# A CIN recommender on 8 cores: the first block is placed and taken through layer 0 in two halves, and its items are reordered

**Profile.** The page is one execution under the profiler, slowest core; times in us unless marked ns, Lnnn a source line. Parts: engine busy times, 40 slices in busy tenths (PEclk is TensorE's granted clock), DMA queues, the critical chain, the costliest instruction groups (busy, mean ns, idle before and its releaser), DMA issues.

```text
span 279.1 us, 2780 instructions; the slowest of 8 cores (275.7 to 279.1 us)
## 1 busy us (share of the span) xinstructions
PE 257.4 (92%) x862; PEld 158.3 (57%) x862; DVE 223.0 (80%) x210; ACT 198.1 (71%) x257; POOL 215.7 (77%) x133
## 2 busy tenths in 40 slices
PE   0899498999999999999999999999999999998996
PEld 0343264567546655666466655665567546754674
DVE  0435857998989988998899889988998899958900
ACT  2332954999399948996699849984998499919523
POOL 4875598699889988999899989998899149932900
PEclk9999889999999999999999999999999999999999
DMA  6939279559704960398019920891169720000000
GB/s 140 266 64 220 52 183 204 113 96 264 148 16 105 247 146 7 60 257 188 10 20 232 219 46 16 225 237 32 20 175 221 174 78 0 2 0 1 0 0 2
DMA packets 14113, 31.31 MB, mean 112 GB/s; under 512 B 3377, under 2 KB 9090, under 8 KB 12050
## 3 DMA queue, kind: packets, MB, share of 16 engines
q1 hardware_dynamic: 9266, 27.88, 43.8%
q10 hardware_dynamic: 2784, 2.72, 3.6%
q0 software_dynamic: 2048, 0.53, 2.0%
HBM read 30.36 MB, written 0.75 MB: 111 GB/s over the span
## 4 chain that ended last, share of the span: by engine, by line
DVE 32%; PE 26%; ACT 16%; issue 14%; DMA 6%; POOL 6%; SPq 0%; DVEq 0%
DVE z_cut L727 10%; ACT z_hi L603 8%; DVE psum L727 7%; PE psum L431 6%; PE psum L437 6%; PE psum L448 6%; POOL emb L355 6%; DVE z_lo_D L735 5%; PE psum L438 5%; DVE z L694 5%; DMA emb<-table,index_sb 3%; DVE cin L740 3%; ACT psum L524 2%; DVE zsq_cut L700 2%; DMA x<-x_rows 2%
## 5 line engine op out<-in xcount | busy, mean ns | idle before, releaser
L366 POOL TENSOR_TENSOR z_lo_P<-z_cut,z_hi 128x1024 fp32r<-128x1024 f32 x64 | 152.3, 2407 | 31.0 <-ACT z_hi L603 27.0
L437 PE MATMUL psum<-z_hi,w_hi 128*128 128x512 f32 x192 | 81.7, 425 | 10.9 <-ACT z_hi L603 9.2
L524 ACT ACTIVATE psum<-psum,bias_sb 32x512 f32<-32x512 f32 (+1 forms) x96 | 62.1, 647 | 40.5 <-issue 23.7
L727 DVE TENSOR_TENSOR z_cut<-xrep,psum 128x1024 f32<-128x1024 f32 x64 | 76.3, 1214 | 4.1 <-ACT psum L524 4.1
L438 PE MATMUL psum<-z_hi,w_lo 128*128 128x512 f32 x192 | 76.7, 400 | 0.0
L355 POOL DMA_INDIRECT emb<-table,index_sb x64 | 62.9, 983 | 15.9 <-issue 14.9
L603 ACT ACTIVATE z_hi<-z_cut 128x1024 fp32r<-128x1024 f32 x64 | 66.7, 1055 | 3.0 <-DVE z_cut L727 2.3
L431 PE MATMUL psum<-z_whole,w_full 128*128 128x512 f32 x128 | 60.2, 592 | 0.3 <-DVE z_whole L727 0.3
L437 PEld LDWEIGHTS psum<-z_hi,w_hi 128*128 128x128 f32 x192 | 36.4, 189 | 38.6 <-ACT z_hi L603 24.4
L727 DVE TENSOR_TENSOR z_whole<-xrep,psum 128x1024 f32<-128x1024 f32 x32 | 38.9, 1215 | 14.0 <-issue 8.0
L448 PE MATMUL psum<-z_lo_P,w_hi 128*128 128x512 f32 x128 | 46.4, 443 | 0.0
(11 more groups left out here) (55 smaller groups left out, 115.8 us busy)
## 6 DMA issues: line engine op xcount, KB each, us to landing
xrep<-x_rows SPq DMA_DIRECT2D x64, 256.0 KB
z<-x_rows SPq DMA_DIRECT2D x14, 512.0 KB, 7.3
x<-x_rows SPq DMA_DIRECT2D x7, 256.0 KB, 5.6
xrep<-w_cut ACTq DMA_DIRECT2D x2, 768.0 KB
emb<-table,index_sb POOLq DMA_INDIRECT x64
w_full<-w_whole ACTq DMA_DIRECT2D x1, 512.0 KB
x_rows<-emb SPq DMA_DIRECT2D x8, 64.0 KB, 1.6
wt_sb<-wt SPq DMA_DIRECT2D x2, 256.0 KB, 13.2
```

The lines of the kernel that those rows point to most:

```text
L366: pool.tensor_tensor(z_lo["P"][:, slot(b, it, "P", LOW_RING["P"]), :, :], z_cut[:, slot(b, it, "P", CUT_RING), :, :], z_hi[:, slot(b, it, ...
L437: pe.matmul(acc, w_hi[:, w, m, :], z_hi[:, z, m, :], start=(first and m == 0), stop=False)
L524: return act.activation(out_, in_, ACT.Relu, bias=b)
L727: dve.tensor_tensor(z, xrep[:, b % 2, 2 * (p % MATES):2 * (p % MATES) + 2, :], h.unsqueeze(1).broadcast_to([P, 2, TOK]), ALU.mult).then_in ...
```

**Starting point.**

| what | value |
|---|---|
| time before, three runs | 284.1 us median (280.85 to 285.2) |
| profiled execution, its own time | 281.37 us |
| its span, slowest of 8 cores (core 1) | 279.1 us; the cores lie between 275.7 and 279.1 |
| busy share on core 1 | PE 92%, DVE 80%, POOL 77%, ACT 71% |
| granted TensorE clock, core means | 0.988 to 1.000 |
| HBM read and written | 31.11 MB by core 1 |

**Computes.**

```python
e = stack([tbl_f[ids[:, f]] for f in range(32)], axis=1)        # (2048, 32 fields, 16)
def cin(x):                                                    # three layers, 128 outputs each
    x0 = h = x; xs = []
    for i in range(3):
        z = (x0[:, :, None, :] * h[:, None, :, :]).reshape(B, F * G, E)
        y = relu(einsum('oc,bce->boe', W[i], z) + b[i][None, :, None])
        keep, h = (y[:, :64], y[:, 64:]) if i < 2 else (y, y)
        xs.append(keep)
    return sum(concatenate(xs, axis=1), axis=2)
t = concatenate([cin(e), dense_ctx], axis=1)
y = relu(relu(t @ W_top1 + b_top1) @ W_top2 + b_top2) @ W_top3
```

**Patch.** The eight gathers of block 0 count on two semaphores, four gathers each; casting, spreading, placing, squares, products and layer 0 are done once for each half of the columns (256 of 512). Placed tiles move to other PSUM banks. `xrep` of block 0 comes in four steps of four transfers of 128 KB, where it came in two steps of four of 256 KB; the items of layer 1 in block 0 follow the order p = 0, 1, 4, 5, 2, 3, 6, 7. Their kinds go from PPDPPFDF to FFDFPPDF. Six items rather than four have whole weights in SBUF, so `w_full` grows from 512 to 768 KB. All four turned copies of `h` in block 0 are made ahead of item 0; the cast of the first weights moves behind the first half on ScalarE, and the low part of the second weights moves from VectorE to GpSimd, behind the gathers of block 1. The warming matmuls ahead of the placing go from 8 to 4. TensorE waits for the cut weights at the first cut item, not ahead of item 0. Blocks 1 to 7 keep their order and kinds.

```diff
+PARTS = 2
+PART = WIDE // PARTS
...
+FIRST_ITEMS = [(1, p) for g in range(LOADS) for p in range(PAIRS) if p % MATES // (MATES // LOADS) == g] + ITEMS[PAIRS:]
...
-KIND = ["PPDPPFDF" + "FPPDPPDF"] * STEPS
+KIND = ["FFDFPPDF" + "FPPDPPDF"] + ["PPDPPFDF" + "FPPDPPDF"] * (STEPS - 1)
 ALL = tuple(range(N_ITEMS))
 
 
+def item(b, it):
+
...
-WHOLE = tuple(it for it in ALL if any(of_kind(b, it, "F") for b in range(STEPS)))
-CUT = tuple(it for it in ALL if any(of_kind(b, it, "DP") for b in range(STEPS)))
+WHOLE = tuple(i for i in ITEMS if any(item(b, it) == i and of_kind(b, it, "F") for b in range(STEPS) for it in ALL))
+CUT = tuple(i for i in ITEMS if any(item(b, it) == i and of_kind(b, it, "DP") for b in range(STEPS) for it in ALL))
...
+ACT_FIRST_TURN = (-1, -1, -1, -1)
...
-WARM = 8
+WARM = 4
...
-        z0_placed = [psum[:, bank, :] for bank in (6, 7, 1, 2)]
+        x4_placed_psum = [psum[:, bank, 0:GROUPS * PART].rearrange("p (r t) -> p r t", r=GROUPS) for bank in (5, 1)]
+        z0_placed = [[psum[:, bank, :].rearrange("p (j r t) -> p j r t", j=2, r=GROUPS) for bank in banks]
+                     for banks in ((6, 7), (2, 3))]
...
-                sp.wait_ge(gathered[n], 16 * GATHERS)
+                if n:
+                    sp.wait_ge(gathered[n], 16 * GATHERS)
+                else:
+                    for part in range(PARTS):
+                        sp.wait_ge(gathered_first[part], 16 * GATHERS // PARTS)
                 sp.dma_start(x_rows[n, 0:FIELDS, :].rearrange("f (r t) -> (f r) t", r=GROUPS), emb[:, n, :]
                              ).then_inc(x_stored[n], 16)
...
                 if n == 1:
-                    sp.wait_ge(zsq_ready, 1)
-                    sp.wait_ge(z0_ready, KT0 - 1)
+                    sp.wait_ge(zsq_ready, PARTS)
+                    sp.wait_ge(z0_ready, 2 * PARTS)
                 else:
-                    sp.wait_ge(x4_ready, n)
+                    sp.wait_ge(x4_ready, n - 1 + PARTS)
                 sp.dma_start(x4[:, :], x_rows[n, 0:FIELDS, :].unsqueeze(1).broadcast_to([FIELDS, PER, TOK])
                              ).then_inc(x4_loaded, 16)
...
+
+            def load_rep_first(k):
+
+                for q in range(QUADS):
+                    first = q * TILES + 2 * k
+                    fields = x_rows[0, first:first + 2, :].rearrange("(o k) t -> o (k t)", o=1)
+                    sp.dma_start(xrep[q * QUAD:(q + 1) * QUAD, 0, 2 * k:2 * k + 2, :].rearrange("p k t -> p (k t)"),
+                                 fields.broadcast_to([QUAD, 2 * TOK])).then_inc(rep_first[k], 16)
...
             store_x(0)
             sp.wait_ge(x_stored[0], 16)
-            for g in range(LOADS):
-                load_rep(0, g)
+            for k in range(MATES):
+                load_rep_first(k)
             store_x(1)
             load_x4(1)
             load_z0(1)
 
...
-                ).then_inc(gathered[n], 16)
+                ).then_inc(gathered[n] if n else gathered_first[c * PARTS // GATHERS], 16)
...
             for n in range(2):
                 for c in range(GATHERS):
                     gather(n, c)
+            part = w_parts[1]
+            pool.wait_ge(w_hi_ready, 2)
+            pool.tensor_tensor(w_lo[:, part, :, :], w_staged[:, part, :, :], w_hi[:, part, :, :].bitcast(F32),
+                               ALU.subtract).then_inc(w_lo_ready[1], 1)
             for b in range(STEPS):
...
-            def place_fields():
-
-                tiles = [(x4_psum, 0)] + [(bank, 1 + j) for j, bank in enumerate(z0_placed)]
-                pe.wait_ge(select_ready, 1)
-                pe.wait_ge(spread_ready, 1)
-                for bank, s in tiles[0:2]:
-                    pe.matmul(bank, select[:, s, :], spread_hi, start=True, stop=False)
-                pe.wait_ge(spread_ready, 2)
-                for bank, s in tiles[0:2]:
-                    mm = pe.matmul(bank, select[:, s, :], spread_lo, start=False, stop=True)
-                    mm.then_inc(tile_placed if s else x4_placed, 1)
-                for bank, s in tiles[2:]:
-                    pe.matmul(bank, select[:, s, :], spread_hi, start=True, stop=False)
-                    pe.matmul(bank, select[:, s, :], spread_lo, start=False, stop=True).then_inc(tile_placed, 1)
+            def place_fields(part):
+
+                tiles = [(x4_placed_psum[part], 0)] + [(z0_placed[part][j // 2][:, j % 2, :, :], 1 + j) for j in range(KT0 - 1)]
+                rows_hi, rows_lo = of_part(spread_hi, part), of_part(spread_lo, part)
+                if not part:
+                    pe.wait_ge(select_ready, 1)
+                pe.wait_ge(spread_ready, 2 * part + 1)
+                for bank, s in (tiles[0], tiles[1], tiles[3]):
+                    pe.matmul(bank, select[:, s, :], rows_hi, start=True, stop=False)
+                pe.wait_ge(spread_ready, 2 * part + 2)
+                for bank, s in (tiles[0], tiles[1], tiles[3]):
+                    mm = pe.matmul(bank, select[:, s, :], rows_lo, start=False, stop=True)
+                    if not s:
+                        mm.then_inc(x4_placed, 1)
+                for bank, s in (tiles[2], tiles[4]):
+                    pe.matmul(bank, select[:, s, :], rows_hi, start=True, stop=False)
+                    pe.matmul(bank, select[:, s, :], rows_lo, start=False, stop=True).then_inc(tile_placed, 1)
+
+            def layer0_first(part):
+
+                for j in range(KT0 - 1):
+                    if j % 2 == 0:
+                        pe.wait_ge(z0_ready, 2 * part + j // 2 + 1)
+                    mm = pe.matmul(of_part(acc0, part), w0_sb[:, j, :], of_part(z0[:, j, :], part),
+                                   start=(j == 0), stop=(j == KT0 - 2))
+                    if j == SQ_AFTER:
+                        pe.wait_ge(w_sq_ready, 1)
+                        pe.wait_ge(sq_cut, part + 1)
+                        pe.matmul(of_part(acc0, part), w_sq[:, :], of_part(zsq_cut[:, :], part), start=False, stop=False)
+                if part == PARTS - 1:
+                    mm.then_inc(l0_done, 1)
...
+                if b == 0 and not of_kind(b, it, "F"):
+                    pe.wait_ge(w_hi_ready, layer)
+                    pe.wait_ge(w_lo_ready[layer - 1], 1)
...
-            place_fields()
-            layer0(0)
+            for part in range(PARTS):
+                place_fields(part)
+                layer0_first(part)
             for _ in range(WARM_GAP):
 
                 pe.matmul(acc2, w0_sb[:, 0, :], w0_sb[:, 0:4, :].rearrange("p k c -> p (k c)"), start=True, stop=True)
             pe.wait_ge(w_whole_loaded, 16)
-            pe.wait_ge(w_hi_ready, 2)
...
-            def cut_rows():
-
-                act.wait_ge(gathered[0], 16 * GATHERS)
-                act.activation(emb_hi, emb[:, 0, :], ACT.Copy).then_inc(emb_cut, 1)
-                act.wait_ge(x4_placed, 1)
-                act.activation(x4[:, :], x4_psum, ACT.Copy).then_inc(x4_ready, 1)
+            def cut_rows(part):
+
+                act.wait_ge(gathered_first[part], 16 * GATHERS // PARTS)
+                cols = slice(part * PART, (part + 1) * PART)
+                act.activation(emb_hi[:, cols], emb[:, 0, cols], ACT.Copy).then_inc(emb_cut, 1)
+
+            def take_first(part):
+
+                act.wait_ge(x4_placed, part + 1)
+                act.activation(of_part(x4[:, :], part), x4_placed_psum[part], ACT.Copy).then_inc(x4_ready, 1)
+                act.wait_ge(x4_ready, part + 1)
+                act.activation(of_part(zsq_cut[:, :], part), of_part(x4[:, :], part), ACT.Square)
+                act.activation(x4_placed_psum[part], of_part(x4[:, :], part), ACT.Square).then_inc(zsq_ready, 1)
...
             act.wait_ge(w0_loaded, 32)
             act.activation(w_sq[:, :], w0_sb[:, KT0 - 1, :], ACT.Copy).then_inc(w_sq_hi_ready, 1)
+            cut_rows(0)
+            take_first(0)
             act.wait_ge(w_loaded[0], 16)
             act.activation(w_hi[:, w_parts[0], :, :], w_staged[:, w_parts[0], :, :], ACT.Copy).then_inc(w_hi_ready, 1)
-            cut_rows()
-            take_squares(0)
+            cut_rows(1)
+            take_first(1)
             act.wait_ge(w_loaded[1], 16)
             act.activation(w_hi[:, w_parts[1], :, :], w_staged[:, w_parts[1], :, :], ACT.Copy).then_inc(w_hi_ready, 1)
             begin_layer0()
             for b in range(STEPS):
-                for q in range(ACT_TURN.count(-1)):
+                turn = ACT_TURN if b else ACT_FIRST_TURN
+                for q in range(turn.count(-1)):
                     turn_h0(b, q)
                 for it in ALL:
                     if of_kind(b, it, "DP"):
                         high_part(b, it)
-                    if it in ACT_TURN:
-                        turn_h0(b, ACT_TURN.index(it))
+                    if it in turn:
+                        turn_h0(b, turn.index(it))
...
+            def spread_rows(part):
+
```

(120 more changed lines are left out.)

3 lines of the change are left out of this document (1 added, 2 removed).

**Forecast.** It took only block 0's own chain to bound the opening, then block 1's x4, which starts no earlier; the opening's gain turns into waits, small terms leave about -1 us: 283.0 us, range 279.8 to 285.6.

**Outcome.** The kernel now needs 0.72% more time.

The changed kernel takes 284.31 us (median of 22 runs), the kernel before 281.76 us (median of 22). The ratio is 1.0072, with an interval from 1.004 to 1.0104: some 2 us slower (0.0072 of 281.76), not 1 us faster. Ten runs of the changed kernel lay between 292 and 296 us, at a lower granted clock on two or more cores; every ratio in this document leaves such runs out, and where no ratio is given too few others were left. The other runs of the changed kernel lie close together, 283.68 to 284.42 us; those of the kernel before spread from 280.27 to 285.45 us.

What follows compares the result with a forecast made beforehand.

Steps and rivals of the forecast that it cites:

- Up to item 4 that is 3 to 4 us: Block 0's opening: an earlier item 0 plus VectorE's vanished wait for xrep were to gain 3 to 4 us by item 4.
- an earlier item 0: Block 0, layer 1: item 0 was to start near 22 to 23 us instead of 25.14.
- a wait that goes: VectorE's 2.27 us wait at 29.76 for the second half of xrep was to vanish, items 2 and 3 using landed tiles.
- From the second cast to layer 0's output: Block 0's second half: cast, spreads, placing, copy, products and last matmuls were to take about 5 us.
- The gain turns into longer waits: Block 1's squares and layer 1's last casts: 3 us gained ahead was to become longer waits, since x4 lands no earlier.
- The two small terms: Block 1: gathers up to 2 us sooner from finer xrep; against it, a 1.05 us cast behind the squares and 256 KB more.
- The named risk: Block 1's gathers: smaller xrep transfers and larger w_full hold them up, x4 lands 2 us later, giving 286 us.

**Why the prediction was wrong in its direction, and where it held.**

The main cause of the slower time: on the four cores of one die TensorE's signal that the second half is placed reaches the engine that waits for it 6 to 7 us after the matmuls were started, at 26.4 to 27.4 us, and the split puts a copy, squares, products and a half of layer 0 behind that signal. Layer 0's output of block 0 then starts at 31.7 to 32.7 us (23.8 to 27.6 before on the same cores), block 1's squares at 40.2 to 41.2 (35.5 to 38.9), and the spans are 281.1 to 282.2 us (275.7 to 279.1). On three cores of the other die, where the signal comes in time, the spans are 277.0 to 277.8 us, little more than before (276.7 to 276.9).

With the split alone undone, and all the rest of the change kept, the late copy was gone: in a run in which that die kept a clock of 0.98 to 1.00 its spans were 276.3 to 279.1 us, where no run of the changed kernel has one under 280.5. That is one run of four cores, and two cores of another (277.4 and 277.7); no ratio could be taken.

- **"Up to item 4 that is 3 to 4 us" gained failed; it is the step that turned the sign.** It added up durations of instructions and took every hand-over between engines for prompt. (Its own terms, 2 to 3 us for an earlier item 0 and 2.27 for a wait that goes, would even add to more than 4.) The profile before had the warning: on cores 1 and 3 layer 0's output started at 27.34 and 27.55, not at 23.8, though TensorE's last matmul ended at about 24.6 on core 1. ScalarE of core 1, TensorE of core 1 and ScalarE of core 3 in the kernel before ("remote" says that no record shows what ended the wait):

```profile
27.34 2.66 ACT L524 ACTIVATE psum<-psum,bias_sb 64x512 f32<-64x512 f32 x4 [4.96 <-remote]
...
23.61 1.02 PE L413 MATMUL psum<-z,w_sb 128*128 128x512 f32 x2
...
27.55 2.65 ACT L524 ACTIVATE psum<-psum,bias_sb 64x512 f32<-64x512 f32 x4 [5.28 <-remote]
```

  The forecast left those two cores out and computed from core 0. Before, nothing but the output itself stood behind a late signal; with the split, an engine waits for TensorE a second time just as that stretch begins, and 5.3 us of work come after it, part of them at half of TensorE's clock.
- **On the die with prompt signals the opening was mis-sized too.** From the second cast to layer 0's output I expected 5 us, and it took 5.2 (18.38 to 23.60 on core 5). But that cast did not start at 15.8: it stood behind the first half's work and the cast of the weights (17.01 to 18.48) on ScalarE. The first four gathers landed at 14.05 us, only 1.7 ahead of the store that waits for all eight. The output came at 23.60 instead of 23.94: a gain of 0.3 us, not 3. The other term, VectorE's wait for the second half of xrep, held: on core 5 it fell from 2.63 to 0.71 us, and VectorE came to the third item at 28.02 instead of 30.27.
- **"The gain turns into longer waits" held.** On cores 5 to 7 ScalarE waits 2.16 to 3.34 us for block 1's x4 (1.03 to 1.68 before) and the spans do not shrink. The other way round, with block 0 taken in one part, core 5 had layer 0's output 3.5 us later than before and no longer span, 276.8 us. So the squares of block 1 start at the later of two times: when x4 has landed, 34.6 to 36.4 us on these cores, or 8.5 us after layer 0's output (31.95 to 40.46 on core 0). A lateness of 3 us is hidden by the first; one of 8 us, as here, is not: the squares come 4.9 us later on core 0 than before, and its span is 5.6 us longer.
- **The two small terms cancelled where they can be seen.** The forecast had x4 land up to 2 us sooner, against a cast of 1.05 us more behind the squares. On cores 5 and 7 the squares did start 1.8 and 1.2 us sooner, and the spans were 0.1 us longer: on core 5 TensorE now stood idle 2.38 us until 37.11 and 0.83 until 39.12 for casts of ScalarE, where it had no such wait between 34.8 and 38.6 us before. On core 6 x4 came 0.6 us later.
- **The named risk was another one.** As the strongest way to a slower time, 286 us, I named finer transfers and a larger w_full that delay x4. With the finer transfers alone on the kernel before, the ratio was 1.002 (0.9973 to 1.0068), with the larger w_full alone 0.9966 (0.9917 to 1.0015). One core of the changed kernel does look like it: on core 4 x4 landed at 39.28 us and the span is 281.2. But core 1 of the kernel before had its squares as late as 38.86, so this is no mark of the change.

What the runs exclude as the cause of the late signal, each time with ScalarE idle over 7 us on the affected die: these cores' transfers of xrep (with none issued before 26.79 us the copy came at 26.33), the number of weight packets (384 in place of 2304: 26.55), the size of w_full and the kinds of the first items (26.17), and ScalarE's order (26.17). With the second half's work given to VectorE, it is VectorE that waits, until 25.98, and the kernel took 285.94 us. That what comes from TensorE is late, and not the engine that waits for it, is shown; why it is late is not. Since the ends of matmuls are modelled in the record, it is also open whether TensorE's result itself comes late or only its signal.

**What to carry to other kernels.**

Before you split a hand-over in two to start earlier, look at every core's timeline for releases that come late, "remote" above all, and price the new hand-over at what the worst core shows, with all the work behind it. An opening may be shortened only down to the next wait that doesn't move; find that wait (here block 1's x4, at 34.6 to 36.4 us), since up to it lateness is as free as earliness is worthless. Ask also when the first half's input really lands and whether the in-order engine is free for the second.

**What the runs showed of the hardware.**

- One die of a chip can have a stretch in which signals come late. Most late releases came at 26 to 28.5 us whatever the kernel did (one came at 21.3), on cores 0 to 3 of two chips and 4 to 7 of a third. SyncE was slower in it too. Its issues of xrep in the changed kernel, core 0 and then core 5:

```profile
17.43 10.30 SPq L343 DMA_DIRECT2D xrep<-x_rows  x16
...
17.35 7.51 SPq L343 DMA_DIRECT2D xrep<-x_rows  x16
```

  With none issued before 26.79, the issues then ran at the usual pace: 3.58 us for 8.
- In the same stretch the trace holds far fewer updates of semaphores on that die. Counted from 16 to 26 us:

```
changed kernel:  core 0: 19    core 5: 234
kernel before:   core 0: 60    core 1: 47    core 5: 177
```

  Over the whole span it holds 3203 on core 0 and 4054 on core 5, which run the same program; so records are missing there, and a wait put down to "remote" can be one whose record is missing.

  The Trainium skill ("NOTIFIC — the notification-queue block", section 7.1) says that inside the block that writes such records nothing is lost, as it holds its producers back instead, and that this can throttle an engine. That would fit the late signals and the slower issues, though not the missing records, which must be lost elsewhere if the page holds here; no run here shows it, as all runs were recorded in the same way.
- The two-part opening did not keep TensorE busy through the wait: on core 0, 7 us without matmuls brought its granted clock from 1.00 to 0.50, and it was at 0.87 on average from 32 to 36 us.
